# Query softmax and weighted means in two parts with a running maximum, with other output buffers and another setup order

### Which function is being tuned?

```python
x = x + 0.5 * ffn(layernorm(x))
# attention on h = layernorm(x), dh = 64, scale = 1/8
mixed_q = h @ Wq + bq
mixed_k = h @ Wk + bk
q_w = softmax((mixed_q @ Wqa + bqa) * scale, axis=1)        # over the 4096 tokens
pooled_q = einsum('bsh,bshd->bhd', q_w, mixed_q by heads).reshape(b, 1, dm)
mixed_qk = mixed_k * pooled_q
k_w = softmax((mixed_qk @ Wka + bka) * scale, axis=1)
pooled_k = einsum('bsh,bshd->bhd', k_w, mixed_qk by heads)
x = x + (pooled_k * mixed_q) @ Wt + bt + mixed_q
x = x + 0.5 * ffn(layernorm(x))
# ffn(x): s = x @ Win + bin; g = sum_h relu(s[..., None] * W1 + b1) * W2 + b2; g @ Wout + bout
```

### Which lines change?

The query softmax is done in two parts. Part 0 is the blocks of tiles 0 to 4, part 1 those of tiles 5 to 7. In steps 8 and 9 of the input pass VectorE takes part 0's maximum, subtracts it, and multiplies the exponentials by the tokens' inverse deviations; TensorE multiplies chunks 0 to 2 of the weighted mean with them in steps 9 and 10, and chunks 3 to 7 at the start of phase B. Part 1 uses the maximum over both parts, and part 0's results are multiplied by the exponential of the difference of the two maxima. The key softmax stays whole. The values are brought into token order by 32 transposes into two banks, where it was 32 products into four.

The joined sequence uses four output buffers for its last two tiles. In the setup the large weight load is cut in two with small loads ahead of and between them, VectorE sums five of its eight chunks and ScalarE three, and two fills of constants go from VectorE to GpSimd.

```diff
-        return 2 + n % 2 if joined(si) else n % 4
-
-    ob_no, ob_used = {}, [0] * 4
+        return 2 + n % 2 if joined(si) and n % (4 * NT) < 4 * (NT - 2) else n % 4
...
-        e.dma_start(out=wqf_s, in_=wqT_l).then_inc(S["ld_wqf"], 16)
         e.dma_start(out=eyef_s[:], in_=eye_l).then_inc(S["ld_eye"], 16)
         e.dma_start(out=inner_s[:], in_=inner_l).then_inc(S["ld_set"], 16)
         e.dma_start(out=pairs_s[:], in_=pairs_l).then_inc(S["ld_set"], 16)
+        e.dma_start(out=wqf_s[:, 0:4], in_=wqT_l[:, 0:4]).then_inc(S["ld_wqf0"], 16)
+        e.dma_start(out=chan_s[:], in_=chan_l).then_inc(S["ld_set"], 16)
+        e.dma_start(out=hb_s[:], in_=hb_l).then_inc(S["ld_set"], 16)
+        e.dma_start(out=wka_s[:], in_=wka_l).then_inc(S["ld_set"], 16)
+        e.dma_start(out=wqf_s[:, 4:NCH], in_=wqT_l[:, 4:NCH]).then_inc(S["ld_wqf1"], 16)
...
-                for s in range(2, 4):
-                    e.wait_ge(S["d_ob%d" % s], 16 * 2 * NT * si)
+                for s in range(4):
+                    e.wait_ge(S["d_ob%d" % s], 16 * ob_by[si - 1][s])
...
-        xn_load(0, 0, 0, 4)
         e.dma_start(out=wqab_s[:], in_=wqa_l).then_inc(S["ld_small"], 16)
         e.dma_start(out=wa_s[:, :, FM:NY], in_=woutT_l).then_inc(S["ld_small"], 16)
+        xn_load(0, 0, 0, 4)
         for n in others[1::2]:
             e.sem_clear(S[n])
         e.sem_inc(go, 1)
         e.wait_ge(go, 2)
-        for t in range(1, NT):
+        for t in range(1, 3):
+            xn_load(0, t, 0, 4)
+        e.memset(gte_s[64:128, :], 0.0).then_inc(S["g_one"], 1)
+        e.memset(mg_s[64:128, :], 0.0)
+        e.wait_ge(S["g_one"], 1)
+        e.memset(gte_s[64:65, :], 1.0).then_inc(S["g_one"], 1)
+        for t in range(3, NT):
...
+                if k == NT:
+                    e.wait_ge(S["s_sT"], in_no["a", 0, NT - 1])
+                    turned_max(0, 0, pb[early_bank[0][0]])
...
+                if k == NT + 2:
+                    e.wait_ge(S["s_g"], g_no["a", 0, NT - 1])
+                    early_weighted(0, (0, 1, 2))
...
+                if k == NT:
+                    spread_max(0, 0, pb[early_bank[0][0]][:, 128:128 + H])
...
-            for i in range(4):
-                for b in range(8):
-                    mm = e.matmul(pb[gt_bank(si, i)][:, b * FM:(b + 1) * FM],
-                                  gte_s[0:FM, blk(8 * i + b)], eyeb_s[0:FM, 0:FM], start=True,
-                                  stop=True)
+            for i in range(2):
+                out = pb[gt_bank(si, i)].bitcast(BF16)
+                for b in range(16):
+                    mm = e.transpose(out[:, b * FM:(b + 1) * FM], gte_s[0:FM, blk(16 * i + b)],
+                                     eyeb_s[0:FM, 0:FM])
...
-        def pooled(si, side):
-            n = 2 * si + side
-            e.wait_ge(S["s_gt"], 4 * (si + 1))
-            e.wait_ge(S["v_pm"], n + 1)
-            e.matmul(pb[4][0:H, 0:128], pm_s[:], eyef_s[:], start=True, stop=True).then_inc(
+        def turned_max(si, stage, bank):
+            e.wait_ge(S["v_pm"], 3 * si + stage + 1)
+            e.matmul(bank[0:H, 0:128], pm_s[:], eyef_s[:], start=True, stop=True).then_inc(
                 S["p_tp"], 1)
-            e.wait_ge(S["v_nd"], n + 1)
...
+        def spread_max(si, stage, out):
+            e.wait_ge(S["v_nd"], 3 * si + stage + 1)
+            e.matmul(out, onesf_s[0:H, :], nd_s[:], start=True, stop=True).then_inc(
+                S["p_bc"], 1)
+
+        def weighted(si, cs, part, bank, last=False):
+            n0, n1 = q_blocks[part].start, q_blocks[part].stop
+            for c in cs:
+                for nb in range(n0, n1):
+                    mm = e.matmul(bank[:, c * H:(c + 1) * H], xn(si, nb)[:, blk(c)],
+                                  er_s[:, nb, :], start=(c == 0 and nb == n0),
+                                  stop=(last and c == NCH - 1 and nb == n1 - 1),
+                                  skip_group_check=True)
+            return mm
+
+        def weighted_values(si, part, out):
+            n0, n1 = q_blocks[part].start, q_blocks[part].stop
+            for nb in range(n0, n1):
+                rows = 128 if nb < NB - 1 else 66
+                mm = e.matmul(out[0:rows, :], gflat_s[:, nb * 66:nb * 66 + rows],
+                              er_s[:, nb, :], start=(nb == n0), stop=(nb == n1 - 1),
+                              skip_group_check=True)
+            mm.then_inc(S["p_gs"], 1)
+
+        def early_weighted(si, cs):
+            e.wait_ge(S["v_er"], 3 * si + 1)
+            mm = weighted(si, cs, 0, pb[early_bank[si][1]], True)
+            if NCH - 1 in cs:
+                mm.then_inc(S["p_pool"], 1)
+
+        def pooled_query(si):
+            e.wait_ge(S["s_gt"], 2 * (si + 1))
             e.wait_ge(S["s_rr"], NT * (si + 1))
-            e.matmul(pb[5][:, 0:H], onesf_s[0:H, :], nd_s[:], start=True, stop=True).then_inc(
-                S["p_bc"], 1)
-            e.wait_ge(S["v_er"], n + 1)
+            turned_max(si, 1, pb[0])
+            early_weighted(si, (3, 4))
+            spread_max(si, 1, pb[1][:, 0:H])
...
+            early_weighted(si, (5, 6, 7))
             e.wait_ge(S["v_gone"], si + 1)
+            weighted_values(si, 0, pb[early_bank[si][0]][:, 256:256 + H])
+            e.wait_ge(S["v_er"], 3 * si + 2)
+            weighted_values(si, 1, pb[3][:, 0:H])
+            weighted(si, range(0, 4), 1, pb[2])
+            e.wait_ge(S["v_dn"], 2 * si + 1)
+            e.matmul(pb[1][:, H:2 * H], onesf_s[:], dn_s[:], start=True,
+                     stop=True).then_inc(S["p_dn"], 1)
+            weighted(si, range(4, NCH), 1, pb[2])
+            e.wait_ge(S["v_mx"], at(si, "wg1"))
+            e.wait_ge(S["ld_tail"], 16 * (si + 1))
+            for c in range(NCH):
+                mm = e.matmul(pb[2][:, c * H:(c + 1) * H], tail_s[:, blk(c)], wgk_s[:],
+                              start=False, stop=(c == NCH - 1), skip_group_check=True)
+            mm.then_inc(S["p_pool"], 1)
+
+        def pooled_key(si):
+            turned_max(si, 2, pb[4])
+            spread_max(si, 2, pb[5][:, 0:H])
+            e.wait_ge(S["v_er"], 3 * si + 3)
...
+                    if joined(si) and (k, b) == (NT, 2):
+                        e.wait_ge(S["v_ext"], 10 * NT * (si + 1))
+                        turned_max(si + 1, 0, pb[early_bank[si + 1][0]])
+                    if joined(si) and (k, b) == (NT, 3):
+                        spread_max(si + 1, 0, pb[early_bank[si + 1][0]][:, 128:128 + H])
+                    if joined(si) and (k, b) == (NT + 1, 3):
+                        early_weighted(si + 1, (0, 1))
+                    if joined(si) and (k, b) == (NT + 2, 2):
+                        early_weighted(si + 1, (2,))
...
+        e.wait_ge(S["ld_wqf0"], 16)
+        e.tensor_reduce(out=wmean_s[:, 0, 0:4], in_=wqf_s[:, 0:4, :], axis=AX.X,
+                        op=ALU.add).then_inc(S["v_wm"], 1)
+        e.wait_ge(S["ld_wqf1"], 16)
+        e.tensor_reduce(out=wmean_s[:, 0, 4:5], in_=wqf_s[:, 4:5, :], axis=AX.X,
...
+            if stage == 1:
+                e.tensor_tensor(out=sm_s[:, 0:1], in0=sm_s[:, 0:1], in1=sm_s[:, 1:2],
+                                op=ALU.max).then_inc(S["v_mx"], 1)
+                e.wait_ge(S["v_mx"], at(si, "run1"))
...
+        def weights_of(bs):
+            e.tensor_tensor(out=er_s[:, bs], in0=scores[:, bs],
+                            in1=stats["r1"][:, bs].unsqueeze(2).broadcast_to(
+                                [128, bs.stop - bs.start, H]),
                             op=ALU.mult).then_inc(S["v_er"], 1)
+
+        def early_max(si):
+            bs = q_blocks[0]
+            e.wait_ge(S["v_sc"], NT * si + QT)
+            e.tensor_reduce(out=pm_s[:], in_=scores_h[:, :, bs], axis=AX.X,
+                            op=ALU.max).then_inc(S["v_pm"], 1)
+
+        def early_reference(si):
+            reference(si, 0, pb[early_bank[si][0]], 0)
+
+        def early_less(si):
+            maxima = pb[early_bank[si][0]][:, 128:128 + H]
+            less_max(si, 0, q_blocks[0], maxima)
+            e.tensor_copy(out=f_s[:], in_=maxima).then_inc(S["v_mx"], 1)
+
+        def early_weights(si):
+            e.wait_ge(S["s_exp"], 4 * si + 1)
+            e.wait_ge(S["s_sqa"], 4 * NT * (si + 1))
+            e.wait_ge(S["s_sqc"], 4 * NT * si)
+            weights_of(q_blocks[0])
+            e.tensor_reduce(out=rd_s[:], in_=scores_h[:, :, q_blocks[0]], axis=AX.X,
+                            op=ALU.add).then_inc(S["v_gy"], 1)
+
+        def softmax_query(si):
+            bs = q_blocks[1]
+            e.wait_ge(S["v_sc"], NT * (si + 1))
+            e.tensor_reduce(out=pm_s[:], in_=scores_h[:, :, bs], axis=AX.X,
+                            op=ALU.max).then_inc(S["v_pm"], 1)
+            e.wait_ge(S["p_dg"], NP * (round_of["a", si, NT - 1] + 1))
+            e.memset(gtok_s[:, :, FM:FM + 1], 1.0)
+            e.tensor_scalar(out=gtok_s[:, :, FM + 1], in0=xs_s[:, :, 1], scalar1=-1.0 / D,
```

(130 more changed lines are left out.)

93 lines of the change are left out of this document (47 added, 46 removed).

### What did one profiled run look like?

One profiled execution on the slowest core, in us unless ns is written; L12 is line 12 of the kernel. 1 busy time (PEld: TensorE's weight loads), 2 busy tenths in 40 slices (PEclk: granted clock), 3 DMA queues, 4 the chain that ended last, 5 costly groups with the idle time before them and its releaser, 6 DMA issues.

```text
span 796.3 us, 18036 instructions; the slowest of 8 cores (789.8 to 796.3 us)
## 1 busy us (share of the span) xinstructions
PE 631.9 (79%) x6542; PEld 376.0 (47%) x6542; DVE 450.7 (57%) x1179; ACT 279.7 (35%) x559; POOL 35.8 (4%) x57
## 2 busy tenths in 40 slices
PE   1367767557599999999999964566899999999974
PEld 1355555446345555444545431466355555555531
DVE  4264667504312456777778776422423568777876
ACT  0873894300021255454544534200111233323320
POOL 1100100000000100010000000100000000000000
PEclk9989898555599999999999976555799999999986
DMA  8999994997663954865785774853000002232225
GB/s 235 123 177 205 167 175 79 121 291 144 136 88 128 162 92 120 188 141 140 180 178 119 183 201 166 221 191 111 1 1 1 7 35 105 95 113 113 98 115 212
DMA packets 43656, 106.65 MB, mean 134 GB/s; under 512 B 5356, under 2 KB 9708, under 8 KB 41904
## 3 DMA queue, kind: packets, MB, share of 16 engines
q0 software_dynamic: 16688, 38.71, 32.2%
q1 hardware_dynamic: 26880, 66.77, 24.4%
HBM read 96.47 MB, written 46.40 MB: 179 GB/s over the span
## 4 chain that ended last, share of the span: by engine, by line
PE 63%; DVE 15%; issue 10%; DMA 5%; ACT 4%; DVEq 1%; SPq 0%; ACTq 0%; POOL 0%; POOLq 0%
PE psum L866 25%; PE psum L831 6%; PE psum L720 4%; PE psum L869 3%; PE psum L606 3%; PE psum L597 3%; PE psum L879 3%; PE psum L888 3%; DVE r_s L1416 2%; DMA r_s<-wqT_l 2%; DVE hbuf_s L1057 2%; DMA xy_d<-xy_s 2%; PE psum L749 2%; PE psum L809 1%; PE psum L587 1%
## 5 line engine op out<-in xcount | busy, mean ns | idle before, releaser
L866 PE MATMUL psum<-m_s,xT_s 128*128 128x512 bf16 x960 | 251.4, 378 | 3.3 <-DVE r_s L1416 3.1
L1479 ACT ACTIVATE junk_s<-xN_s 128x1024 bf16<-128x1024 bf16 x120 | 126.8, 1057 | 156.6 <-DVE xN_s L1335 150.0
L866 PEld LDWEIGHTS psum<-m_s,xT_s 128*128 128x128 bf16 x960 | 91.5, 97 | 111.8 <-issue 4.9
L1335 DVE SCALAR_TENSOR_TENSOR xN_s<-psum,stat_r,xN_s 128x512 bf16<-128x512 f32 x112 | 83.6, 749 | 83.4 <-PE psum L879 83.0
L869 PE MATMUL psum<-m_s,xT_s 128*128 128x130 bf16 x480 | 105.9, 221 | 0.0
L1057 DVE TENSOR_SCALAR hbuf_s<-sT_s,pairs_s,nb_s 128x512 bf16<-128x512 bf16 (+1 forms) x200 | 76.5, 445 | 1.2 <-ACT sT_s L1495 0.8
L1416 DVE TENSOR_TENSOR r_s<-psum,xN_s 128x512 f32<-128x512 f32 x112 | 71.1, 682 | 6.2 <-PE psum L888 5.5
L597 PE MATMUL psum<-hbuf_s,w2d_s 128*64 128x256 bf16 (+1 forms) x400 | 48.3, 335 | 11.9 <-DVE hbuf_s L1057 11.2
L831 PE MATMUL psum<-r_s 128*128 128x512 bf16 (+1 forms) x320 | 51.6, 322 | 0.1
L869 PEld LDWEIGHTS psum<-m_s,xT_s 128*128 128x128 bf16 x480 | 46.3, 97 | 7.1
L879 PE MATMUL psum<-mg_s,gte_s 128*128 128x512 bf16 x128 | 48.3, 378 | 0.0
(11 more groups left out here) (209 smaller groups left out, 785.6 us busy)
## 6 DMA issues: line engine op xcount, KB each, us to landing
out<-r_s SPq DMA_DIRECT2D x64, 512.0 KB, 2.9
xN_s<-xN POOLq DMA_DIRECT2D x8, 1024.0 KB, 23.1
xT_s<-xT POOLq DMA_DIRECT2D x8, 1024.0 KB, 11.4
xN_s<-xN POOLq DMA_DIRECT2D x16, 512.0 KB, 7.4
r_s<-wqT_l SPq DMA_DIRECT2D x1, 4096.0 KB, 18.6
r_s<-wqc_d SPq DMA_DIRECT2D x2, 2048.0 KB, 15.6
wqc_d<-m_s SPq DMA_DIRECT2D x1, 2048.0 KB, 25.2
r_s<-wtT_l POOLq DMA_DIRECT2D x1, 2048.0 KB, 21.7
```

Source lines behind the costliest of these rows:

```text
L866: e.matmul(out[:], x[:, c, blk(b)], m_s[:, c, half(v)], start=(c == 0), stop=False)
L1335: e.scalar_tensor_tensor(out=x, in0=banks[:, v, :], scalar=stats["r1"][:, nb:nb + 1], in1=x, op0=ALU.mult, op1=ALU.add).then_inc(S["v_x2"], 1)
L1479: e.activation(out=junk_s[:], in_=x, func=AF.Square, bias=0.0, scale=1.0, accum_out=stats[key][:, nb:nb + 1]).then_inc(S[name], 1)
```

### What were the times without the change?

| | us |
|---|---|
| time, median of 3 runs (lowest to highest) | 801.59 (800.82 to 804.09) |
| the profiled execution's own time | 797.82 |
| its span (slowest core, core 1) | 796.3 |
| spans of the eight cores | 789.8 to 796.3 |
| TensorE busy | 631.9 (79%) |
| VectorE busy | 450.7 (57%) |
| ScalarE busy | 279.7 (35%) |
| GpSimd busy | 35.8 (4%) |

### What was expected?

Around the query softmax the prediction saw a serial chain through VectorE, TensorE and ScalarE. Softmax gain, early work, buffers and setup gave 801.6 - 11 + 5 - 1.5 - 2 = about 792 us, range 784 to 799 us.

### Faster or slower?

New time over old: 1.0051, so slower.

| | before | after |
|---|---|---|
| time, median of 13 runs, us | 803.39 | 806.97 |
| ratio after to before, 95% interval | | 1.0051 (1.0029 to 1.0074) |
| the profiled execution's own time, us | 797.82 | 804.78 |
| spans of the eight cores, us | 789.8 to 796.3 | 794.4 to 803.1 |
| VectorE busy / GpSimd busy, us | 450.7 / 35.8 | 453.1 / 44.2 |

The change made the kernel slower by 0.5%, about 4 us. I had forecast 792 us. One of the 13 runs of after took 831.67 us in a slower state that some executions show, and the ratio leaves it out. The profiled execution of before was a quick one of its kernel (797.8 us where the median is 803.4), so the difference of the two spans overstates the loss.

A forecast was written before the change was run, and what follows sets the result against it.

The forecast's parts named there:

- 11 us off the chain: Query softmax of both sequences: splitting it shortens the serial chain by 5.6 us a sequence, 11 us in all.
- 5.6 us a sequence off the chain: Query softmax stretch: products leaving and shrunken reductions and elementwise work, less about 0.8 us given back, save 5.6 us a sequence.
- I leave the issue gap where it is: Weighted mean, second sequence: TensorE's 2.5 us idle on instruction issue among the 256 products was assumed unchanged.
- the 4.6 us for products that leave the stretch: Weighted mean: 160 of 256 products move to the last input steps and TensorE's waits for the running maximum, saving 4.6 us.
- Early VectorE work, 2.5 us each: Input steps: early maximum, subtraction, weighting and sum add about 3 us of VectorE work; charged 2.5 us a sequence, 5 us.
- Four buffers, 1.5 us: Last two tiles of the joined sequence: four output buffers remove VectorE's 2.3 us wait on a store, counted as 1.5 us.
- Setup, 2 us gained: Setup: three ScalarE row sums instead of eight free it some 6 us sooner; an xy store wait likely swallows most, leaving 2 us.
- The strongest way to the other side: Late projected tiles, TensorE's inserted waits and setup DMA order: 4 us a sequence more, 2 us at the start, about 802 us.

### Why was the prediction wrong?

The change took 806.97 us against 803.39 us, a ratio of 1.0051 (1.0029 to 1.0074); the prediction was 792 us with a range of 784 to 799 us, and 5 in 100 for slower.

**The main cause, in short.** The prediction took 11 us off the chain for the shorter query softmax. Almost none of it reached the end, since in each sequence something else took the softmax's place on the chain: in the first the loading of TensorE's own instructions (from the last correction product to the building of the combined matrix 79.2 us before and 79.4 us after), in the second a weight fetch (from the last correction product to the query projection 22.6 us before and after). What was meant to be free or to help then decided the sign. The clearest loss is in the last steps in which the first sequence's output and the second's input share the engines (the joined steps), from the last product to the last output sum: 40.4 us before and 42.9 us after, of which the early products are about 1.8 us. Everything but the split took 1.0053 (1.0026 to 1.0079) times as long as before, the split alone 1.0045 (1.0013 to 1.0078).

**"5.6 us a sequence off the chain", second sequence.** The step that failed. The stretch itself was sized nearly right: with the weight fetch cut to an eighth, the time from the last correction product to the query projection was 20.1 us without the split and 15.4 us with it, 4.7 us less. But two fetches of 2 MB begin only behind the last tile's store and loads in SyncE's program, and on the profiled core the second took 19.73 us to land. With the full fetch the stretch was 22.6 us before and 22.6 us after. After the change the softmax's result lay ready for 6 us on that core. Before it, on the profiled core, the fetch was issued at 505.3 us and landed 18.0 us later, at 523.3 us, and the softmax ended at 524.2 us, so there was under 1 us to win without a faster or earlier fetch. I had read the chain of waits but not how much earlier the next contender ended. The fetch is not the whole account: with it cut short in both kernels, the changed one still took 801.7 us and the unchanged one 799.4 us, so the 4.7 us were lost again elsewhere.

**"5.6 us a sequence", first sequence.** Here the failed step was "I leave the issue gap where it is", and with it the 4.6 us for products that leave the stretch. From the last correction product to the building of the combined matrix, TensorE waited 17.8 us for VectorE and ScalarE before and 14.5 us after, as means over the cores, but its idle time on issue rose from 11.8 us to 15.2 us, and its busy time stayed (49.6 and 49.7 us). The same holds over all kernels: busy 49.5 to 50.0 us in every one, waits of 17.8 to 18.2 us in the seven without the split and 14.0 to 14.5 us in the four with it, and on issue 11.8 to 14.0 us without it and 12.9 to 17.7 us with it. In all, the seven took 80.4 us on average (79.2 to 81.7 us) and the four 79.5 us (77.3 to 81.6 us): 0.9 us of 5.6. Up to the query projection alone, the waits fell from 7.4 to 4.3 us, issue rose from 2.3 to 5.9 us, and TensorE was busy for 13.2 us before and 13.6 us after: the 60 early products run behind the last correction there, so none of the 256 left the stretch.

The idle time on issue is for the most part TensorE waiting for its instructions. Of its 38 gaps on issue over 1 us in this stretch before, on eight cores, 34 have a DMA packet of 16 KB of instructions in them and end 1.1 to 2.0 us behind it. In the second sequence a gap of 2.3 us stood among the products on all eight cores, and on none when the fetches were cut short, where the packet began 13.9 us after the last correction and not 17.2 us. The Trainium skill says in "Runtime: NRT & Kernel Launch", section Instruction fetch mechanics, that an engine fetches its instructions through a DMA queue of its own while it runs, and calls the cost mostly hidden. The trace agrees on the queue, and over the whole kernel on the cost: 54 packets of 16 KB a core, against 63 gaps over 1 us on eight cores together. In the streams of 27 ns products it was not hidden.

**"Early VectorE work, 2.5 us each".** For the first sequence the cost was a little over half of that; for the second the reason was wrong. From the first score-weight product to the last correction of the first sequence, the kernels with the split took 86.4 us on average and those without 84.9 us (the fills alone left out): 1.4 us more. The early products are behind that correction, so it was not they; that it is VectorE's early work is argued, as no run took that work away alone. In the joined steps, the three kernels with early products took 42.5 to 43.2 us and the seven without the split 40.4 to 42.2 us. With the 60 early products moved behind the inputs, to the start of the softmax's own phase, and VectorE's early work left in place, it was 41.1 us. So there TensorE's products cost about 1.8 us, standing ahead of the last output product in its order, and no cost of VectorE's 3 us is seen. I had booked the products as hidden.

**"Four buffers, 1.5 us".** The wait on a store went away on every core, and no time came of it: the buffers alone took 0.9989 (0.9965 to 1.0014) times as long, and the steps they act on 40.8 us against 40.4 us. The 2.3 us that I started from were those of one core. One other had 1.3 us, and six had none.

**"Setup, 2 us gained".** With the new loads alone the score weights began 1.1 us sooner (59.3 us against 60.4 us) and the last correction of the first sequence came 0.8 us sooner (143.7 us against 144.5 us), and the kernel took 0.9993 (0.9968 to 1.0018) times as long: too little to tell from nothing. What I left out of the sum were the fills. With the fills alone moved to GpSimd the kernel took 1.0102 (1.0069 to 1.0135) times as long. VectorE's operations stopped while GpSimd filled: 3.55 us for one that takes 0.15 us, 4.54 us for a group of 1.26 us. The Trainium skill has this in "SBUF — State Buffer", section Who interferes with whom: VectorE's copies and scalar operations in some modes share a pair of ports with GpSimd, whoever starts first keeps it for a whole instruction, and reductions stay out of it. By that rule the trace agrees: the row sums ran beside the same fills in 4.41 us, the 4.40 us that they take without them. In the changed kernel the fills lie beside just these row sums and a copy out of PSUM that kept its 0.69 us, so this stop is not what made the change slower.

**The strongest way to the other side**, as the prediction put it, named late projected tiles, TensorE stopped at the inserted waits and a harmful order of loads, for 802 to 803 us. The first sequence's last tile did come 1.4 us later in the kernels with the split; the order of loads was harmless.

**What stays open.** With the loads and the fills together the setup took 1.0037 (1.0012 to 1.0061) times as long, less than the fills alone, and in that kernel too the fills lie beside work that they don't slow. Where its 3 us go was not found. The stretch from the query projection to the combined matrix is longer in it (58.4 us against 56.4 us), but the kernel before with nothing but short fetches, the same up to there, has 58.3 us, and each kernel was traced in one execution only. The two-bank transposes were not tried by themselves, so that part of the split's cost may be theirs. The parts' losses do not add up to the whole's, within their intervals. These were left as they are.

### What carries over to other kernels?

Before work is taken off a chain, look for what ends next at the same join: here a fetch landed within a microsecond or so of a softmax, and cutting 4.7 us from the softmax moved nothing. Cut the rival's wait for one run, by a shorter transfer, and the hidden gain or its absence in that stretch is seen at once; look at the whole time beside it, which here did not follow. In a stream of many small products the loading of the instructions is such a contender too: removing waits from it gains only what the instructions allow. A fill or copy moved to an idle GpSimd is not free while VectorE works beside it: look at what VectorE does in those microseconds. Small products put early into an in-order queue stand ahead of whatever follows there, so they are only free where that follower would wait anyway.

### What did the runs show of the hardware?

- A fill of 3.5 us on GpSimd stopped VectorE's scalar operations beside it for its length (0.15 us became 3.55 us). It left f32 reductions alone (4.41 us against 4.40 us) and a bf16 copy out of PSUM (0.69 us with and without it). A fill of 1.1 us did not lengthen three small operations beside it (0.15 to 0.17 us).
- Idle time on issue of TensorE among small products lay where a 16 KB packet of instructions arrived: 52 of 63 gaps over 1 us in the kernel before.
- It depended on DMA traffic: a gap of 2.3 us in a 22.6 us stretch went away on all eight cores when 4 MB of fetches were cut to an eighth.
- Where waits were removed from a stream of small products, its idle time on issue rose: by 3.4 us from before to after, where the waits fell by 3.3 us, and by 1.1 us with the split alone (12.9 us against 11.8 us), where they fell by 3.4 us. Without the split it differed by 2.2 us between kernels with the same program there.
